# Dividing the output of a local attention by its sums instead of dividing its probabilities

### What does this kernel compute?

```python
def local_attention(q, k, v):            # 8 heads of 64, windows of 128 queries, 256 keys
    ...
    sim = jnp.einsum('bhwid,bhwjd->bhwij', bq, bk)
    mask = (i < j) | (i > j + WINDOW) | (j == -1)
    sim = jnp.where(mask, -jnp.finfo(sim.dtype).max, sim)
    attn = jax.nn.softmax(sim, axis=-1)
    out = jnp.einsum('bhwij,bhwjd->bhwid', attn, bv)
    return out.reshape(b, h, n, d)

def _layer(x, wqkv, qs, ksc, wo, lg, lb, w1, b1, w2, b2):
    ...
    o = local_attention(q, k, v)
    x = x + o.transpose(0, 2, 1, 3).reshape(b, n, INNER) @ wo
    h = shift_token(x)                   # half of the channels come from the token before
    ...                                  # layer norm, gated feed-forward
    return x
```

### Which lines change?

The probabilities stay unscaled and are transposed as soon as their exponentials are there. Once per window the eight reciprocals of each query are taken, spread over the 64 columns of each head (`rs_wide`), transposed on PE into the layout of the output (`turn_sums`), copied out of their PSUM bank (`rs_T`, `spread_sums`), and multiplied into the output of `pv` (`scale_out`), which now goes to `oT_full`; the high part and the remainder are taken from there. The sums share the two PSUM banks of the transposed probabilities.

```diff
+        rs_wide = sb("rs_wide", [P, INNER])
+        rs_T = sb("rs_T", [P, PAIRS * P])
+        oT_full = sb("oT_full", [P, PAIRS * P])
...
         def prob_bank(n):
-            return ps[4 + n % 2]
+            return ps[4 + (n + n // PAIRS) % 2]
+
+        def rs_bank(w):
+            return ps[4 + (PAIRS + 1) * (w + 1) % 2 ^ 1]
...
             def turn_prob(o, n):                                            # PE
 
                 w, m = divmod(n, PAIRS)
-                pe.wait_ge(prob_ready, nth(o, NSIM, n + 1))
-                if n >= 2:
-                    pe.wait_ge(pT_ready, nth(o, NSIM, n - 1))
+                pe.wait_ge(exp_ready, nth(o, 2 * NSIM, 2 * n + 2))
+                if n >= 2 and m == 1:
+                    pe.wait_ge(rs_spread, nth(o, 4, w))
+                elif n >= 2:
+                    pe.wait_ge(pT_ready, nth(o, NSIM, n if m == 0 else n - 1))
...
+            def turn_sums(o, w):                                            # PE
+                pe.wait_ge(rs_ready, nth(o, 4, w + 1))
+                pe.wait_ge(pT_ready, nth(o, NSIM, PAIRS * w + PAIRS - 1))
+                for m in range(PAIRS):
+                    last = pe.transpose(rs_bank(w)[:, tile(m)], rs_wide[:, tile(m)], ident[:])
+                last.then_inc(rs_turned, 1)
...
             def pv(o, w):                                                   # PE
                 pe.wait_ge(pT_ready, nth(o, NSIM, PAIRS * (w + 1)))
                 if w:
-                    pe.wait_ge(oT_ready, nth(o, 4, w))
+                    pe.wait_ge(oT_scaled, nth(o, 4, w))
...
                     if LAG_T <= n < NSIM + LAG_T:                           # PE's S
                         turn_prob(o, n - LAG_T)
+                    if n >= LAG_T and (n - LAG_T) % PAIRS == PAIRS - 1 and n < NSIM + LAG_T:
+                        turn_sums(o, (n - LAG_T) // PAIRS)
...
             def oT_high_part(o, w):                                         # ACT
-                act.wait_ge(pv_filled, nth(o, 4, w + 1))
-                act.activation(oT_parts[:, 0, :, tile(w)], pv_bank[:].rearrange("p (m n) -> p m n", m=PAIRS), ACT.Copy).then_inc(oT_high, 1)
+                act.wait_ge(oT_scaled, nth(o, 4, w + 1))
+                act.activation(oT_parts[:, 0, :, tile(w)], oT_full[:].rearrange("p (m n) -> p m n", m=PAIRS), ACT.Copy).then_inc(oT_high, 1)
...
-            def one_over_sums(o, n):                                        # DVE
-                dve.wait_ge(exp_ready, nth(o, 2 * NSIM, 2 * n + 2))
-                dve.reciprocal(rs[:, 2 * n:2 * n + 2], sums[:, 2 * n:2 * n + 2]).then_inc(rs_ready, 1)
-
-            def normalise(o, n):
-                w, m = divmod(n, PAIRS)
-                dve.wait_ge(rs_ready, nth(o, NSIM, n + 1))
-                for h in range(2):
-                    keys = prob[:, w % 2, m, h, (0 if w else P):2 * P]
-                    last = dve.tensor_scalar(keys, keys, rs[:, 2 * n + h:2 * n + h + 1], None, ALU.mult)
-                last.then_inc(prob_ready, 1)
+            def one_over_sums(o, w):
+                dve.wait_ge(exp_ready, nth(o, 2 * NSIM, 2 * PAIRS * (w + 1)))
+                window = slice(2 * PAIRS * w, 2 * PAIRS * (w + 1))
+                dve.reciprocal(rs[:, window], sums[:, window]).then_inc(rs_single, 1)
+                dve.wait_ge(rs_single, nth(o, 4, w + 1))
+                if w:
+                    dve.wait_ge(rs_turned, nth(o, 4, w))
+                dve.tensor_copy(heads(rs_wide[:]), rs[:, window].rearrange("p (h d) -> p h d", d=1).broadcast_to([P, HEADS, DH])).then_inc(rs_ready, 1)
+
+            def spread_sums(o, w):
+                dve.wait_ge(rs_turned, nth(o, 4, w + 1))
+                dve.wait_ge(oT_scaled, nth(o, 4, w))
+                dve.tensor_copy(rs_T[:], rs_bank(w)[:]).then_inc(rs_spread, 1)
+
+            def scale_out(o, w):
+                dve.wait_ge(pv_filled, nth(o, 4, w + 1))
+                dve.wait_ge(rs_spread, nth(o, 4, w + 1))
+                dve.wait_ge(oT_high, nth(o, 4, w))
+                dve.tensor_tensor(oT_full[:], pv_bank[:], rs_T[:], ALU.mult).then_inc(oT_scaled, 1)
...
             def last_oT(o):
+                scale_out(o, T - 1)
                 oT_rest(o, T - 1)
...
                     if n < NSIM:                                            # DVE's S
                         mask_max(o, n)
-                    if 2 <= n < NSIM + 2:
-                        one_over_sums(o, n - 2)
                     if n < NSIM:
                         exp_shift(o, n)
-                    if 2 <= n < NSIM + 2:
-                        normalise(o, n - 2)
+                    if n % PAIRS == 1 and n > PAIRS and n < NSIM + 2:
+                        one_over_sums(o, n // PAIRS - 1)
                     if o < PASSES - 1 and n == NSIM + LAG_V:
                         sum_squares(o + 1, 0)
                         rotate(o + 1, 0, (0,))
-                    w = {LAG_V + 5: 0, LAG_V + 9: 1, NSIM + LAG_V - 2: 2, NSIM + LAG_V: 3}.get(n)
+                    w = {LAG_V + 5: 0, LAG_V + 9: 1, NSIM + LAG_V - 2: 2}.get(n)
+                    if w is not None:
+                        oT_rest(o, w)
+                    w = {LAG_V + 4: 0, LAG_V + 8: 1, NSIM + LAG_V - 3: 2, NSIM + LAG_V: 3}.get(n)
                     if w is not None and not (o == LAST and w == T - 1):
+                        scale_out(o, w)
+                    if w == T - 1 and o < LAST:
                         oT_rest(o, w)
+                    if n % PAIRS == 0 and n >= 2 * PAIRS and n < NSIM + 2 * PAIRS - 1:
+                        spread_sums(o, n // PAIRS - 2)
```

More of the change, by code:

```diff
@@ L221, in build @@
         sim_filled, masked, nb_ready = sem("sim_filled"), sem("masked"), sem("nb_ready")
-        exp_ready, rs_ready, prob_ready = sem("exp_ready"), sem("rs_ready"), sem("prob_ready")
+        exp_ready, rs_single, rs_ready, rs_turned, rs_spread = sem("exp_ready"), sem("rs_single"), sem("rs_ready"), sem("rs_turned"), sem("rs_spread")
         pT_filled, pT_ready = sem("pT_filled"), sem("pT_ready")
-        pv_filled, oT_high, oT_ready = sem("pv_filled"), sem("oT_high"), sem("oT_ready")
+        pv_filled, oT_scaled, oT_high, oT_ready = sem("pv_filled"), sem("oT_scaled"), sem("oT_high"), sem("oT_ready")
         wo_filled, y_ready, shifted = sem("wo_filled"), sem("y_ready"), [sem(f"shifted{half}") for half in range(2)]
@@ L783, in q_turn @@
                     pe.wait_ge(kT_ready, nth(o, 4, t))
+                elif o:
+                    pe.wait_ge(rs_spread, nth(o, 4, 0))
                 for m in range(PAIRS):
@@ L1405, in oT_rest @@
                 dve.wait_ge(oT_high, nth(o, 4, w + 1))
-                dve.tensor_tensor(oT_parts[:, 1, :, tile(w)], pv_bank[:].rearrange("p (m n) -> p m n", m=PAIRS), oT_parts[:, 0, :, tile(w)].bitcast(F32),
+                dve.tensor_tensor(oT_parts[:, 1, :, tile(w)], oT_full[:].rearrange("p (m n) -> p m n", m=PAIRS), oT_parts[:, 0, :, tile(w)].bitcast(F32),
                                   ALU.subtract).then_inc(oT_ready, 1)
             def last_oT(o):
+                scale_out(o, T - 1)
                 oT_rest(o, T - 1)
```

### What did one profiled run look like?

The page is one execution under the profiler, slowest core; times in us unless marked ns, Lnnn a source line. Parts: engine busy times, 40 slices in busy tenths (PEclk is TensorE's granted clock), DMA queues, the critical chain, the costliest instruction groups (busy, mean ns, idle before and its releaser), DMA issues.

```text
span 454.0 us, 7045 instructions; the slowest of 8 cores (438.5 to 454.0 us)
## 1 busy us (share of the span) xinstructions
PE 418.7 (92%) x2424; PEld 323.3 (71%) x2424; DVE 297.7 (66%) x941; ACT 234.3 (52%) x538; POOL 166.3 (37%) x189
## 2 busy tenths in 40 slices
PE   5999999999874999999899979998998998998896
PEld 2856766688543988787578858766986775686885
DVE  3333355755999657966994787779767777854344
ACT  1252412453766723736995364489725549763230
POOL 1002203634747244940340476524044740000290
PEclk8687788888867788999999989999999998999999
DMA  6755111000011200000030100000500000000011
GB/s 185 225 137 158 56 41 53 0 2 0 1 48 57 88 11 9 1 1 1 1 120 18 54 5 1 0 2 0 163 13 6 1 1 2 0 7 13 7 48 46
DMA packets 22196, 17.97 MB, mean 40 GB/s; under 512 B 9932, under 2 KB 20112, under 8 KB 22160
## 3 DMA queue, kind: packets, MB, share of 16 engines
q1 hardware_dynamic: 22160, 17.52, 13.0%
HBM read 14.37 MB, written 2.10 MB: 36 GB/s over the span
## 4 chain that ended last, share of the span: by engine, by line
PE 62%; DVE 17%; DMA 8%; ACT 7%; issue 3%; POOL 1%; SPq 1%; DVEq 0%; ACTq 0%; POOLq 0%
PE bank L933 12%; PE bank L759 8%; PE bank L955 6%; DMA half_shift<-f 6%; PE bank L823 5%; PE bank L839 4%; PE bank L892 4%; PE bank L701 4%; ACT share_a L1072 4%; PE bank L807 4%; PE bank L678 3%; PE bank L725 3%; DVE share_a L1378 3%; DVE share_a L1397 2%; PE bank L686 2%
## 5 line engine op out<-in xcount | busy, mean ns | idle before, releaser
L1072 ACT ACTIVATE share_a<-share_a,nb,rn 128x256 f32<-128x256 f32 (+1 forms) x128 | 72.0, 566 | 19.0 <-DVE nb L1385 18.5
L759 PE MATMUL bank<-wqkv_sb,hTq 128*128 128x512 f32 x288 | 78.0, 424 | 0.0
L933 PE MATMUL bank<-hTf,w_sb 128*128 128x512 f32 (+1 forms) x330 | 67.9, 358 | 3.3 <-DVE kT_area L1504 1.6
L759 PEld LDWEIGHTS bank<-wqkv_sb,hTq 128*128 128x128 f32 x288 | 57.4, 204 | 13.8 <-issue 1.5
L933 PEld LDWEIGHTS bank<-hTf,w_sb 128*128 128x128 f32 x330 | 53.2, 191 | 14.9 <-DVE hTf L1323 2.8
L823 PE MATMUL bank<-ident,share_a 128*128 128x128 f32 x224 | 39.2, 298 | 17.1 <-ACT share_b L1082 16.2
L1378 DVE CUSTOM_DVE_ANT_0 share_a<-bank,mask 128x256 f32<-128x256 f32 (+1 forms) x128 | 44.6, 385 | 12.7 <-PE bank L807 12.6
L823 PEld LDWEIGHTS bank<-ident,share_a 128*128 128x128 f32 x224 | 26.1, 149 | 32.6 <-DVE share_a L1397 17.7
L1397 DVE TENSOR_SCALAR share_a<-share_a,rs 128x256 f32<-128x256 f32 (+1 forms) x128 | 47.9, 416 | 0.3
L1640 POOL TENSOR_TENSOR rn<-ss,minus_half 128x16 f32<-128x16 f32 x16 | 46.9, 2930 | 1.3
L1536 POOL TENSOR_TENSOR rstd<-mv,eps_t 128x2 f32<-128x2 f32 (+1 forms) x12 | 2.4, 196 | 117.9 <-DVEq L1479 77.6
(11 more groups left out here) (168 smaller groups left out, 769.6 us busy)
## 6 DMA issues: line engine op xcount, KB each, us to landing
w_st<-in_L_ffn_wqkv_dram SPq DMA_DIRECT2D x2, 1536.0 KB, 10.1
w_st<-in_L_ffn_w_dram SPq DMA_DIRECT2D x4, 640.0 KB, 6.1
w_sb<-in_L_ffn_w_dram SPq DMA_DIRECT2D x2, 640.0 KB
x<-in_L_attn_x_dram SPq DMA_DIRECT2D x2, 512.0 KB, 6.9
share_a<-in_L_wmod_dram SPq DMA_DIRECT2D x1, 1024.0 KB, 12.9
x_spill<-x SPq DMA_DIRECT2D x2, 512.0 KB, 2.9
attn_wT<-in_L_ffn_wo_dram SPq DMA_DIRECT2D x2, 512.0 KB, 5.0
w_st<-x_spill SPq DMA_DIRECT2D x2, 512.0 KB, 7.2
```

The lines of the kernel that those rows point to most:

```text
L759: last = pe.matmul(ps[j][:], hTq[:, a, c, tile(t)], wqkv_sb[:, b, c, j * INNER:(j + 1) * INNER], start=(n == 0), stop=(n == len(TERMS) - 1))
L933: last = pe.matmul(w1_bank(o, k)[:, 0:width], w1_sb[:, b, q, at:at + P], hTf[:, a, q, tokens], start=(n == 0), stop=(n == len(TERMS) - 1))
L1072: act.activation(keys, keys, ACT.Exp, bias=nb[:, k:k + 1], scale=rn[:, w, 2 * m + h:2 * m + h + 1], accum_out=sums[:, k:k + 1]).then_inc(e ...
```

### How long did it take before?

| | |
|---|---|
| time, median of 3 runs | 456.55 us (456.11 to 456.94) |
| time of the profiled execution | 455.76 us |
| its span on the slowest core (core 1) | 454.0 us |
| PE busy | 418.7 us (92%) |
| DVE busy | 297.7 us (66%) |
| ACT busy | 234.3 us (52%) |
| POOL busy | 166.3 us (37%) |
| chain that ended last | PE 62%, DVE 17%, DMA 8%, ACT 7%, issue 3% |

### Faster or slower?

The kernel now needs 6.9% more time.

The changed kernel takes 487.75 us (median of 6 runs, 485.44 to 489.96) beside 456.61 us of the kernel before (median of 6 runs, 456.11 to 456.94): ratio 1.0685, 95% interval 1.0626 to 1.0744, so some 31 us slower. Ratios and the differences worked out from them come from the fast runs alone, while the medians hold slower runs too.

The account below looks back on a forecast made before the run. No engine binds throughout: TensorE first waits for VectorE and ScalarE, later runs gapless; VectorE binds the stage's end. Costs of 3.0 against 2 us per pass lose 4 us over four passes, taken as 3: 459.5 us, range 454.5 to 464.

Parts of the forecast that it names:

- a little of it given back in the first: First pass, where GpSimd slows VectorE: some of the loss returns, so 4 us over four passes is taken as 3 us.
- the three forecast costs: Per pass: turning the last two windows' sums 1.2 us, second pair's wait about 0.5 us, serial scaling at the end 1.3 us.
- The sums of the last two windows are turned where TensorE has no gap: 1.2 us: TensorE, late in each pass: transposing the last two windows' sums adds 1.2 us, as TensorE has no idle time there.
- The credit of 2 us per pass for VectorE: VectorE saves about 6 us per pass, but little is on the path, so 2 us per pass was credited.
- the scaling lengthens the end of each pass: End of each pass: scaling ahead of the high part puts 0.68 and 0.60 us in series, 1.3 us.
- The wait of the second pair's transposes for the emptied bank of sums: TensorE, second pair of a window: its turn waits until VectorE empties the sums' bank, about 0.5 us per pass.

### Why was the prediction wrong?

The main cause of the outcome, about half of it, is one wait at one place in TensorE's program. The sums are turned into the PSUM bank that the third pair's probabilities have just used, so TensorE waits there for ScalarE's latest copy; and this stands ahead of the similarities of the next window, which therefore reach VectorE and ScalarE too late. The wait alone, added to the kernel before with no other work, cost 15.5 us (ratio 1.0349, 1.0314 to 1.0384). The same instructions with the sums turned right behind those similarities brought the loss of the whole change from 6.74% to 2.95%, about 17 us.

- The forecast was 3 us of loss, as 3.0 us of costs against 2 us of gains per pass, a little of it given back in the first. The way was right, the size a tenth of what was measured (about 30 us beside before on the same chip). The way was not luck alone, since two of the three forecast costs came; the largest cost was not in the forecast.
- The step that failed: "The sums of the last two windows are turned where TensorE has no gap: 1.2 us". The sums were priced by their work, and only in the windows where TensorE is busy all the time. As work that was right: in the second pass of the changed kernel the turns of the last two windows took 0.63 and 0.44 us on the chain, and 16 transposes more per pass, put into the kernel before without a new wait, cost 5.6 us in four passes, 1.4 on average. But in the first two windows, where TensorE has gaps and the turns were put at nothing, the step carries a wait for the copy one ScalarE step back, where the transposes before it had been content with the copy two steps back. The diff showed this wait; the forecast did not follow what stands behind it in TensorE's queue. In the changed kernel the way from that copy through transposes, a feed-forward piece, similarities and mask to the next exponentials is 4.1 us (224.95 to 229.04 us of the second pass), while ScalarE had one pair of exponentials and a copy to do. Its waits for the shift (the scaled and negated maximum that the exponential needs) rose from 2.4 to 6.7 us in that pass, and from 18.5 to 36.5 us in the whole run; with the wait alone in the kernel before they were 6.1 us in that pass.
- The credit of 2 us per pass for VectorE did not come. VectorE was relieved as forecast (31.3 to 24.9 us busy in the stage of the second pass, against a forecast of 6 us less), but it then waited for similarities, 12.8 us against 3.5. Whether the relief is worth anything once the wait is out of the way stays open: the wait (15.5 us), the 16 transposes (5.6 us) and a VectorE copy ahead of the high part (7.7 us), each put alone into the kernel before, come to 28.8 of 29.9 us and leave nothing for it, but they need not simply add.
- The forecast that the scaling lengthens the end of each pass, because it now comes ahead of the high part, was right in mechanism and size: 1.3 us forecast, 1.4 us measured between the projection and the last transfer (11.3 to 12.7 us), and a copy at that place alone, in the kernel before, lengthens it to the same 12.73 us. In all, that copy cost 7.7 us. The last pass loses more than the others, 2.2 us between its last two transfers (13.9 to 16.1 us); all four ends on its chain come to 6.1 us, and where the rest lies is not shown.
- The wait of the second pair's transposes for the emptied bank of sums, priced at 0.5 us per pass, was not tried by itself. In the second pass of the changed kernel no such wait shows. With the sums turned behind the similarities it shows once in that pass: VectorE's copy of the sums ends at 228.3 us, the transposes follow at 228.45 us, and TensorE stood idle for 0.34 us. So it can be only a small part of the 13 us that remained in that run.

### What carries over to other kernels?

A small step that is put into an in-order queue is priced by three things: its own time, what it waits for, and what stands behind it that another engine will soon need. When a third user is put between two that alternate on two banks, a slack of two steps can become a slack of one, as it did here; look which loop of engines closes over that wait, and issue the work that feeds the others first (here worth about 17 us). What work taken from an engine can win is read from the waits that this engine ended. Here they were small, in a stage of 39 us 2.4 us of ScalarE for VectorE's shift and 2.4 us of TensorE for the scaled probabilities, partly at the same time, and no run shows that any of it was won.

### What did the runs show of the hardware?

In the third pass the stall, in which TensorE waits ahead of the turned sums, cost more than its own length: TensorE's granted clock fell after it. Stretches of 5 us of the third pass in the changed kernel (window, length, busy us and instructions of PE, PEld, DVE, ACT and POOL, granted clock, DMA share, GB/s):

```profile
307.00:312.00 5.00, 5.00 (x33) 3.71 (x33) 2.25 (x13) 4.29 (x15) 0.00 (x0) 1.00 0.00 0
312.00:317.00 5.00, 2.77 (x17) 2.03 (x16) 2.82 (x12) 5.00 (x15) 1.99 (x3) 0.95 0.00 0
317.00:322.00 5.00, 5.00 (x23) 3.33 (x21) 1.01 (x6) 0.84 (x4) 1.88 (x4) 0.71 0.00 0
322.00:327.00 5.00, 4.24 (x38) 2.80 (x36) 4.52 (x20) 5.00 (x12) 0.28 (x1) 1.00 0.00 0
```

and of the same pass before:

```profile
300.00:305.00 5.00, 4.70 (x31) 3.37 (x29) 4.27 (x21) 5.00 (x16) 1.79 (x3) 1.00 0.01 2
305.00:310.00 5.00, 4.31 (x36) 2.90 (x35) 5.00 (x23) 4.16 (x15) 2.19 (x4) 1.00 0.01 3
```

TensorE was waiting for much of the stretch from 312 us; the granted clock then fell to 0.71 in the mean of the next one, a mixture of the levels of 1.2 and 2.4 GHz, and came back after TensorE had been busy throughout. Just there lie the transposes of the sums, the feed-forward piece and the similarities that ScalarE was waiting for: 1.08, 1.71 and 1.45 us on the chain, against 0.63, 0.87 and 1.11 us for the same three in the second pass, where the clock stood at 1.00. That is 1.6 us more at this one place. The Trainium skill, page "TensorE: Matmul & The Clock Gate", section "Part 1: The HAM clock gate", says that the default state is throttled and that activity releases the throttle; these rows agree, with 0.71 behind the stall and 1.00 again after it. With the wait alone in the kernel before, the four feed-forward matmuls behind it took 1.88 us on the chain, against 1.06 us for the same number earlier in that pass; the granted clock of the 5 us around them was 0.69. The fall does not follow every such stall: in the second pass of the changed kernel TensorE waited 2.33 us at this place, in the third 2.23 us, and only in the third did the clock fall; and before, without turned sums, shows a fall to 0.66 in its last pass (382 to 387 us).
